# A four-layer graph network with experts: the neighbour tables become one stream of slots, and the last attention's score chain and row sums are rearranged

## The chip, the cores and the metric

The kernel runs on one core of one Trainium2 chip. The metric is the device time of one execution in microseconds (us). Five engines matter: TensorE (PE in the profile; PEld is its weight load), VectorE (DVE), ScalarE (ACT), GpSimd (POOL) and SyncE (SP), which only issues DMAs and waits.

## What is computed

3125 nodes carry 256 features; 100,000 directed edges (`src`, `dst`, a weight) form the main graph, and 65,536 others the gate graph. Four layers follow each other, each a graph part and a feed-forward part. Two of the graph parts gather rows by edge, and the change touches these two:

```python
# layer 3, graph part: attention with 8 heads of 32 features over the main graph
hp = (x @ W).reshape(n, 8, 32)
e = leaky_relu((hp * att_src).sum(-1)[src] + (hp * att_dst).sum(-1)[dst], 0.2)
ex = exp(e - segment_max(e, dst)[dst])
out = segment_sum(hp[src] * (ex / segment_sum(ex, dst)[dst])[..., None], dst)
# layer 1, gate: the same with 4 heads of 4 numbers over the gate graph (with own loops);
# its result picks 2 of 4 experts for each node
```

The feed-forward part of layer 3 has 8 experts (two products, 256 to 256, with a Gelu between them), of which each node takes 2; the kernel runs all 8 for all nodes and weighs them.

## The kernel before, in words

Nodes are sorted by in-degree and cut into 25 tiles of 128, deepest first; a node is a partition. `build_graphs` sorts the edges on the chip and writes for each graph a table in DRAM: for every tile a number of *slots*, each one source index for each of the 128 nodes. The table is made of blocks (8 slots in the main graph, 4 in the gate graph), and each tile begins with a block of its own, so a tile's depth is rounded up; there are at least 2 or 3 blocks. A node with fewer edges has index 8191 in its spare slots. From the degrees of the inputs the main table has 112 blocks of 8 and the gate table 92 blocks of 4; the depths of the main tiles are 55, 42, 40, 39, 38, 37, 36, 35, 34, 34, 33, 32, 32, 31, 31, 30, 30, 29, 28, 28, 27, 26, 25, then 23 and 20. The blocks are written by small DMAs, even tiles on SP's queue and odd ones on ScalarE's (L239), a fill on VectorE (L638 to L678) going ahead of them. ScalarE's queue also holds the `ranks` DMA (L275) between the main and the gate tables. VectorE ends the stage with `side.place` (L3102 to L3109). `count_neighbours` (L1176) and the attention of layer 2 read the main table too.

The last attention is `attend_heads_beside_experts` (tiles named `l3a_`), and its order is written out by hand. GpSimd gathers one slot per instruction (L2361): 128 rows of 264 numbers (256 features, 8 scores), into a ring of RING = 4 buffers of 8 slots. An index of 8191 is out of bounds and leaves the row in the buffer as it is, so VectorE fills all buffers with FLOOR once (L2504) and resets the scores of a buffer in every step (L2521). GpSimd waits for a buffer with `valued` and SP for the eight gathers (L2344), after which SP reads the next indices (L2326). SP's list begins with 4 index loads and the weights (L2331 to L2338).

One step on VectorE (`edges`) handles 8 slots: scores plus the node's own term (L2520), the reset (L2521), leaky relu (L2522), the running maximum over 9 columns (L2523), the difference (L2524), a copy of the maximum (L2526); then the **tree** that adds the 8 weighed rows of the *previous* step (L2542, L2543, L2544) and adds the sum to `acc` (L2545); then a wait for ScalarE's exponentials (L2385, in PSUM), `acc` times the correction (L2532), the weights' copy (L2533) and the product of the 8 rows by the weights (L2534). A tile is opened by two memsets (L2549, L2550), closed by a last tree, the division and the addition to `x` (L2559 to L2564). All four compute engines walk the same list, in which the experts' steps of the tiles before are cut in at two places of each tile, `at(0)` after the first step and `at(1)` before the last sum. TensorE's part there is, for one turn, eight products of 512 columns (L2455) and sixteen of 256 (L2465); ScalarE applies Gelu (L2399) and VectorE adds the result (L2644). When all tiles are done, the experts of the last ones remain, from 4925 us on.

The gate's attention, `attend_beside_experts` (`l1a_`), has the same form with rows of 24 numbers, units of 4 slots (one or two in a step, through a plan `steps_gate`, 5 register loads in a tile), gathers at L2763, ScalarE's exponentials at L2826, and a tail that stores by node and reads back by gate order (L2770).

## Time and profile before

| | us |
|---|---|
| median of 3 runs (5018.00 to 5023.16) | 5018.57 |
| the profiled execution: its own time | 5024.13 |
| its span | 5022.6 |
| graph stage | 0 to about 640 |
| gate attention (`l1a`) | 2088 to 2641 |
| last attention (`l3a`) | 3640 to 5023 |

The profiled execution has 1.5 us outside its span. Times of all rows are counted from the span's start. "Busy" counts an engine's instructions only; a releaser after "<-" names what ended the idle time before an instruction. "PEclk" is the share of full speed granted to TensorE, whose two levels are 1.2 and 2.4 GHz (0.5 and 1.0).

### The profile page before, as it was taken

How to read it: one execution, taken by the hardware profiler on the slowest of the kernel's cores; microseconds unless marked ns; L12 is line 12 of the kernel's file. 1: busy time of each engine (PE TensorE's matmuls, PEld its weight loads, DVE VectorE, ACT ScalarE, POOL GpSimd, SP SyncE). 2: the span in 40 equal slices, each digit the busy share in tenths (PEclk: the TensorE clock that was granted, in tenths of full speed). 3: DMA queues.
4: the chain of work that ended last, by engine and by line, in shares of the span. 5: the costliest groups of instructions: out<-in, count | busy, mean ns of one | idle time of the engine just before them, and what ended most of it. 6: DMA issues, size and time to landing. Idle time of an engine off the chain costs nothing. (4 is left out here: it accounts for less than half of the span.)

```text
span 5022.6 us, 65763 instructions
## 1 busy us (share of the span) xinstructions
PE 2807.6 (56%) x15279; PEld 2063.4 (41%) x15280; DVE 3201.6 (64%) x7839; ACT 1604.4 (32%) x2736; POOL 2048.8 (41%) x1991
## 2 busy tenths in 40 slices
PE   0531055698798695377862699869400133444447
PEld 0431054587686585355641244357300122222225
DVE  8886687687588656234436654452467777777774
ACT  0143033476476121144431444322201222222222
POOL 1136410200200152677761100026377777777771
PEclk9999999899899697588886799979755566667679
DMA  1412345543552323211214554432343333333220
GB/s 33 78 20 45 17 162 202 173 156 93 179 159 87 116 65 110 92 31 35 41 32 153 178 178 162 169 94 66 99 121 90 90 90 84 94 95 86 76 64 18
DMA packets 343310, 493.63 MB, mean 98 GB/s; under 512 B 172033, under 2 KB 259569, under 8 KB 341108
## 3 DMA queue, kind: packets, MB, share of 16 engines
q1 hardware_dynamic: 204434, 259.76, 16.7%
q0 software_dynamic: 87984, 182.34, 13.7%
q10 hardware_dynamic: 50738, 49.95, 3.1%
q14 instruction: 116, 0.95, 0.1%
q8 instruction: 38, 0.62, 0.1%
HBM read 376.26 MB, written 137.29 MB: 102 GB/s over the span
## 5 line engine op out<-in xcount | busy, mean ns | idle before, releaser
L2361 POOL DMA_INDIRECT l3a_got<-rows,l3a_idx x896 | 946.5, 1056 | 303.0 <-issue 274.5
L2455 PE MATMUL ps<-l3a_xt,l3a_w 128*128 128x512 f32 (+1 forms) x448 | 268.9, 764 | 629.8 <-ACT l3a_h L2399 629.8
L1673 PE MATMUL ps<-l0a_all_rows,l0a_w 128*128 128x257 f32 x2500 | 561.0, 385 | 37.8 <-DVE l0a_w L1782 37.5
L1673 PEld LDWEIGHTS ps<-l0a_all_rows,l0a_w 128*128 128x128 f32 x2500 | 473.9, 191 | 125.6 <-issue 56.7
L2763 POOL DMA_INDIRECT l1a_got<-rows,l1a_idx x384 | 382.8, 997 | 131.1 <-issue 127.2
L2083 PE MATMUL ps<-l2a_table,l2a_count 128*128 128x512 bf16 x1875 | 409.7, 381 | 38.1 <-ACT l2a_count L2008 38.1
L2455 PEld LDWEIGHTS ps<-l3a_xt,l3a_w 128*128 128x128 f32 x448 | 113.1, 278 | 764.5 <-issue 764.2
L2385 ACT ACT_TABLE_LOAD x99 | 127.0, 1283 | 769.0 <-DVEq L2525 769.0
L2083 PEld LDWEIGHTS ps<-l2a_table,l2a_count 128*128 128x128 bf16 x1875 | 184.0, 98 | 264.0 <-issue 46.6
L2786 PE MATMUL ps<-xt,l1w_w 128*128 x640 | 203.8, 477 | 158.0 <-ACT l1a_h L2842 113.0
L1602 ACT ACTIVATE l0a_low<-l0a_across,l0a_factors x600 | 252.0, 496 | 39.6 <-DVE l0a_w L1768 34.7
L2534 DVE TENSOR_TENSOR l3a_v<-l3a_got,ps 128x2048 f32<-128x2048 f32 x112 | 255.1, 2278 | 0.0
L2465 PE MATMUL ps<-l3a_w,l3a_h 128*128 128x256 f32 x800 | 200.9, 407 | 80.6 <-DVEq L2647 79.2
L1567 POOL DMA_DIRECT2D l0a_across<-l_per_tile x24 | 17.2, 718 | 517.4 <-ACT l0a_low L1602 437.6
L2786 PEld LDWEIGHTS ps<-xt,l1w_w 128*128 128x128 f32 x640 | 133.0, 211 | 225.5 <-issue 180.3
L2465 PEld LDWEIGHTS ps<-l3a_w,l3a_h 128*128 128x128 f32 x800 | 161.6, 205 | 128.6 <-issue 106.9
L1782 DVE TENSOR_TENSOR l0a_w<-l0a_w,l0a_held 128x1280 f32<-128x1280 f32 x130 | 193.0, 1486 | 13.2 <-DVE xt L1823 13.2
L2797 PE MATMUL ps<-l1w_w,l1a_h 128*128 128x256 f32 x800 | 181.5, 387 | 30.4 <-ACT l1a_h L2842 30.4
L1979 POOL DMA_DIRECT2D l2a_seen<-l2a_state x13 | 9.2, 707 | 413.0 <-DMA l2a_state<-l2a_seen 388.2
L2797 PEld LDWEIGHTS ps<-l1w_w,l1a_h 128*128 128x128 f32 x800 | 155.2, 194 | 53.4 <-issue 31.5
L1331 PE MATMUL ps<-count_hi,count_lo 64*128 64x25 bf16 x3360 | 126.9, 220 | 71.3 <-DVE count_hi L1405 69.9
L1331 PEld LDWEIGHTS ps<-count_hi,count_lo 64*128 64x128 bf16 x3360 | 118.6, 164 | 83.0 <-issue 83.0
(1002 smaller groups left out, 6522.3 us busy)
## 6 DMA issues: line engine op xcount, KB each, us to landing
l0a_held<-counts SPq DMA_DIRECT2D x130, 640.0 KB
counts<-count_held SPq DMA_DIRECT2D x13, 3200.0 KB
l2a_held<-counts SPq DMA_DIRECT2D x65, 640.0 KB, 3.9
l3a_got<-rows,l3a_idx POOLq DMA_INDIRECT x896
l_y<-l1a_y_sb ACTq DMA_DIRECT2D x20, 640.0 KB
l2a_table<-rows SPq DMA_DIRECT2D x16, 640.0 KB, 6.5
l2a_state<-l1a_fresh ACTq DMA_DIRECT2D x1, 9984.0 KB
l2a_seen<-l2a_state POOLq DMA_DIRECT2D x12, 768.0 KB, 6.0
```

The lines of the kernel that those rows point to most:

```text
L1331: ins = pe.matmul(ps[:, 2 * a + par, j * HI:(j + 1) * HI], lo[rows, a, :, j], hi[rows, a, :, j], start=True, stop=True)
L1602: ins = act.activation(low_at(n * Q + q, h), spread_of(n, 1, first), ACT.Copy, scale=factors[:, C, at:at + 1])
L1673: ins = pe.matmul(sums_of(n, k, D + 1), w[:, at, k * P:(k + 1) * P], all_rows[:, at, 1:RW], start=(at == 0), stop=(at == HI - 1))
L1782: dve.tensor_tensor(chunk(q), chunk(q), held_of(n, q), ALU.mult).then_inc(weighed, 1)
L2083: ins = pe.matmul(bank_of(b, g, k).rearrange("p o n -> p (o n)"), count[:, at, k * P:(k + 1) * P], table[:, part, at, :], start=(at == 0 a ...
L2361: pool.indirect_dma_start(out=got[:, at:at + RW], out_offset=None, in_=rows[:, :], in_offset=bass.IndirectOffsetOnAxis(ap=idx[:, a, k:k + ...
L2455: ins = pe.matmul(ps[:, m, 0:size * P], w1[:, x, k, m * P:(m + 1) * P], xt[:, 0:size, k, :], start=(k == 0), stop=(k == KT - 1))
L2465: ins = pe.matmul(ps[:, 2 + j // 2, (j % 2) * D:(j % 2 + 1) * D], h[:, x % 2, m, j * P:(j + 1) * P], w2[:, x, m, :], start=(m == 0), stop= ...
L2534: ch.add(dve.tensor_tensor(rows_v[:, :, :, 0:DH], buffer(b)[:, :, 0:D].rearrange("p s (h d) -> p s h d", h=H), p[:, 0:SLOTS, :].unsqueeze( ...
L2763: pool.indirect_dma_start(out=got[:, at:at + RW], out_offset=None, in_=rows[:, :], in_offset=bass.IndirectOffsetOnAxis(ap=idx[:, a, k:k + ...
L2786: ins = pe.matmul(ps[:, 2 * (m % 2) + q, 0:(hi - lo) * P], w1[:, x, k, m * P:(m + 1) * P], xt[:, bass.ds(i * C + lo, hi - lo), k, :], star ...
L2797: ins = pe.matmul(ps[:, 4 + j // 2, (j % 2) * D:(j % 2 + 1) * D], h[:, m, j * P:(j + 1) * P], w2[:, x, m, :], start=(m == 0 and j % 2 == 0 ...
```

## The change

Both tables become `table[P, columns]`, one *stream* of slots: a tile takes as many slots as its deepest node has edges (at least 24 in the main graph, 8 in the gate graph), and the next tile begins in the very next slot. Readers take octets of the stream; an octet at a border belongs to two tiles, is gathered once, and is handled by both, each adding a mask of FLOOR over the other's slots. Unused slots point to a row `c.N` that SP writes into DRAM (features 0, scores FLOOR), so the resets and the buffers' memsets go, and GpSimd waits for that row (`blank_in`). By the degrees, the main stream has 820 slots (26 rounds of 32) and the gate stream 321 (11 rounds); counted by tile, VectorE's steps become 127 in the main graph (7, 7, 6, 6, 5, 6, 5, 6, 5 in tiles 0 to 8; 74 in the other sixteen) and 65 in the gate graph (63 before).

The last attention makes the scores of an octet before it weighs the octet before that; ScalarE writes its exponentials to SBUF and copies those of the octet before to PSUM; TensorE adds the eight rows with eight products by the identity, each of 264 columns.

```diff
+def write_table(eng, s, odd, emptied=None):
+
+    eng.wait_ge(s.sized, 1)
+    n = eng.value_load(s.chunk_i[0:1, 0:1], min_val=1, max_val=s.chunks)
+    with eng.Fori(0, n) as k:
+        for half, (lo, hi) in enumerate(s.halves):
+            when(eng, c, s.filled, k * 2 + (half + 1))
+            with eng.Fori((lo + 1 - odd) // 2, (hi + 1 - odd) // 2) as h:
+                t = h * 2 + odd
+                n_units = eng.value_load(s.trips_i[0:1, bass.ds(t, 1)], min_val=1, max_val=s.whole_row)
+                to = eng.value_load(s.dest_i[0:1, bass.ds(t, 1)], min_val=0, max_val=s.columns - WIDE)
+                with eng.Fori(0, n_units) as u:
+                    eng.dma_start(s.table[:, bass.ds(to + u * SLOTS, SLOTS)],
+                                  s.ell[:, bass.ds(t, 1), bass.ds(SLOTS + u * SLOTS, SLOTS)].rearrange("p o s -> p (o s)")).then_inc(s.stored[odd], 16)
+        done = eng.value_load(s.wrote_i[0:1, odd:odd + 1], min_val=1, max_val=s.chunks * NT * s.whole_row)
+        when(eng, c, s.stored[odd], done * 16)
+        with eng.Fori(0, (NT + 1 - odd) // 2) as h:
+            t = h * 2 + odd
+            at = eng.value_load(s.last_i[0:1, 0, bass.ds(t, 1)], min_val=1, max_val=WIDE)
+            to = eng.value_load(s.last_i[0:1, 1, bass.ds(t, 1)], min_val=0, max_val=s.columns - WIDE)
+            eng.dma_start(s.table[:, bass.ds(to, SLOTS)],
+                          s.ell[:, bass.ds(t, 1), bass.ds(at, SLOTS)].rearrange("p o s -> p (o s)")).then_inc(s.closed, 16)
+        if emptied is not None:
+            when(eng, c, s.closed, k * (16 * NT) + 16 * NT)
+            eng.sem_inc(emptied, 1)
...
+        sp.wait_ge(blank, 2)
+        sp.dma_start(rows[c.N:c.N + 1, :], nobody[:, :]).then_inc(blank_in, 16)
...
+        pool.wait_ge(blank_in, 16)
+        with pool.Fori(0, rounds) as q:
             for a in range(RING):
...
-                when(pool, c, valued, q * (2 * RING) + (2 * a + 2))
+                when(pool, c, freed, q * RING + (a + 1))
...
+        def weights(o):
 
             act.wait_ge(shifted, 1)
             act.sem_clear(shifted)
-            act.activation(p, d[:, :, :], ACT.Exp).then_inc(exped, 1)
-
-        def tile(t, b0, b1, at):
-            weights()
+            act.activation(kept(o), d[:, :, :], ACT.Exp).then_inc(exped, 1)
+
+        def lay(o):
+
+            act.wait_ge(released, 1)
+            act.sem_clear(released)
+            act.activation(p, kept(o), ACT.Copy).then_inc(laid, 1)
+
+        def tile(t, begins, ends, at):
+            first, last = begins // SLOTS, ends // SLOTS
+            weights(first)
+            weights(first + 1)
+            lay(first)
             at(0)
-            with act.Fori(b0 + 1, b1) as b:
-                weights()
+            with act.Fori(first + 2, last + 1) as o:
+                weights(o)
+                lay(o - 1)
+            lay(last)
...
+        def sums(o):
+            pe.wait_ge(valued, 1)
+            pe.sem_clear(valued)
+            rows_now = weighed_rows(o)
+            for k in range(ADDED):
+                ins = pe.matmul(totals, c.ident[:, :], rows_now[:, k, :, :].rearrange("p h d -> p (h d)"),
+                                start=(k == 0), stop=(k == ADDED - 1))
+            ins.then_inc(summed, 1)
+
+        def tile(t, begins, ends, at):
+            sums(begins // SLOTS)
             at(0)
+            with pe.Fori(begins // SLOTS + 1, ends // SLOTS + 1) as o:
+                sums(o)
...
+        def scores_of(t, o, row, opening):
+
+            when(dve, c, arrived, o + 1)
             er = c.er[:, bass.ds(t * 8, H)].unsqueeze(1).broadcast_to([P, SLOTS, H])
-            ch(dve.tensor_tensor(e[:, 0:SLOTS, :], scores, er, ALU.add))
-            ch.add(dve.tensor_scalar(scores, e[:, 0:SLOTS, :], 0.0, FLOOR, ALU.mult, ALU.add))
+            ch(dve.tensor_tensor(e[:, 0:SLOTS, :], buffer(o)[:, :, D:RW], er, ALU.add))
+            if row is not None:
+                ch(dve.tensor_tensor(e[:, 0:SLOTS, :], e[:, 0:SLOTS, :], mask_of(masks, row, H), ALU.add))
             ch(dve.scalar_tensor_tensor(e[:, 0:SLOTS, :], e[:, 0:SLOTS, :], SLOPE, e[:, 0:SLOTS, :], ALU.mult, ALU.max))
             ch(dve.tensor_reduce(top[:, :], e[:, :, :].rearrange("p s h -> p h s"), AX, ALU.max))
+            if not opening:
+                dve.wait_ge(exped, 1)
+                dve.sem_clear(exped)
             ch(dve.tensor_tensor(d[:, :, :], e[:, :, :], top[:, :].unsqueeze(1).broadcast_to([P, SLOTS + 1, H]), ALU.subtract))
             dve.sem_inc(shifted, 1)
             ch.add(dve.tensor_copy(e[:, SLOTS, :], top[:, :]))
+        def values_of(o, opening, closing):
+
+            rows_now = weighed_rows(o)
+            if closing is not None:
+                dve.wait_ge(exped, closing)
+                dve.sem_clear(exped)
+            dve.wait_ge(laid, 1)
+            dve.sem_clear(laid)
+            ch.add(dve.tensor_copy(rows_now[:, :, :, DH], p[:, 0:SLOTS, :]))
+            ch.add(dve.tensor_tensor(rows_now[:, :, :, 0:DH], buffer(o)[:, :, 0:D].rearrange("p s (h d) -> p s h d", h=H),
+                                     p[:, 0:SLOTS, :].unsqueeze(3).broadcast_to([P, SLOTS, H, DH]), ALU.mult))
+            ch.join()
+            dve.sem_inc(released, 1)
             if not opening:
                 add_sums()
-
-            dve.wait_ge(exped, 1)
-            dve.sem_clear(exped)
-            ch.add(dve.tensor_tensor(acc[:, :, :], acc[:, :, :], spread(p[:, SLOTS, :], DH + 1), ALU.mult))
-            ch.add(dve.tensor_copy(rows_v[:, :, :, DH], p[:, 0:SLOTS, :]))
-            ch.add(dve.tensor_tensor(rows_v[:, :, :, 0:DH], buffer(b)[:, :, 0:D].rearrange("p s (h d) -> p s h d", h=H),
-                                     p[:, 0:SLOTS, :].unsqueeze(3).broadcast_to([P, SLOTS, H, DH]), ALU.mult))
-            ch.join()
-            dve.sem_inc(valued, 2)
+                ch(dve.tensor_tensor(acc[:, :, :], acc[:, :, :], spread(kept_last(o), DH + 1), ALU.mult))
+            dve.sem_inc(valued, 1)
         def add_sums():
 
-            rows = rows_v
-            ch(dve.tensor_tensor(rows[:, 0:4, :, :], rows[:, 0:4, :, :], rows[:, 4:8, :, :], ALU.add))
-            ch(dve.tensor_tensor(rows[:, 0:2, :, :], rows[:, 0:2, :, :], rows[:, 2:4, :, :], ALU.add))
-            ch(dve.tensor_tensor(rows[:, 0, :, :], rows[:, 0, :, :], rows[:, 1, :, :], ALU.add))
-            ch(dve.tensor_tensor(acc[:, :, :], rows[:, 0, :, :], acc[:, :, :], ALU.add))
-
-        def tile(t, b0, b1, at):
+            dve.wait_ge(summed, 1)
+            dve.sem_clear(summed)
+            ch(dve.tensor_tensor(acc[:, :, :], by_head(totals), acc[:, :, :], ALU.add))
+
+        def tile(t, begins, ends, at):
             ch.restart()
             ch.add(dve.memset(e[:, SLOTS, :], START))
             ch.add(dve.memset(acc[:, :, :], 0.0))
             ch.join()
-            edges(t, b0, True)
+            first, last = begins // SLOTS, ends // SLOTS
+            scores_of(t, first, begins % SLOTS, True)
+            scores_of(t, first + 1, None, False)
+            values_of(first, True, None)
+            dve.sem_inc(freed, 1)
+            ch.restart()
             at(0)
-            with dve.Fori(b0 + 1, b1) as b:
-                edges(t, b, False)
+            with dve.Fori(first + 2, last) as o:
+                ch.restart()
+                scores_of(t, o, None, False)
+                values_of(o - 1, False, None)
+                dve.sem_inc(freed, 1)
+            ch.restart()
+            scores_of(t, last, SLOTS + ends % SLOTS, False)
+            values_of(last - 1, False, 1)
+            dve.sem_inc(freed, 1)
+            ch.restart()
+            values_of(last, False, None)
```

In the gate's attention a step always takes 8 slots, adds a mask, and needs 2 register loads in a tile; its reset (L2945) goes too. In the fill some 12 operations on one row of 25 numbers and two copies of 8 slots are added for each graph, and the plan for the gate (L680 to L703) goes.

## Rows read from the trace of the kernel before

**Rows 1.** The page's share of each engine and the clock over 40 slices.
```profile
PE 2807.6 (56%) x15279; PEld 2063.4 (41%) x15280; DVE 3201.6 (64%) x7839; ACT 1604.4 (32%) x2736; POOL 2048.8 (41%) x1991
...
PEclk9999999899899697588886799979755566667679
```

**Rows 2.** Windows of the last attention: busy (count) per engine, PEclk, DMA share, GB/s.
```profile
3670.00:3900.00 230.00, 13.45 (x47) 10.66 (x47) 163.96 (x345) 26.12 (x47) 178.13 (x171) 0.51 0.34 88
...
4500.00:4880.00 380.00, 162.88 (x459) 97.11 (x460) 288.66 (x636) 100.30 (x130) 277.68 (x263) 0.70 0.30 77
...
4925.00:5023.00 98.00, 76.90 (x285) 52.09 (x284) 28.69 (x87) 20.76 (x29) 7.78 (x8) 0.92 0.03 10
```

**Rows 3.** Groups of instructions, 3640 to 5023 us: busy, mean ns, idle before, releasers.
```profile
L2361 POOL DMA_INDIRECT l3a_got<-rows,l3a_idx x896 | 946.5, 1056 | 303.0 <-issue 274.5 <-DVEq L2537 20.8 <-DVEq L2505 7.7
...
L2534 DVE TENSOR_TENSOR l3a_v<-l3a_got,ps 128x2048 f32<-128x2048 f32 x112 | 255.1, 2278 | 0.0
...
L2542 DVE TENSOR_TENSOR l3a_v<-l3a_v 128x1056 f32<-128x1056 f32 x112 | 140.7, 1256 | 3.2 <-DVE l3a_v L2534 0.4
```

**Rows 4.** The waits of the last attention, 3660 to 4920 us: total, times, longest.
```profile
DVE l3a_e L2520 <- SPq L2344: 85.3, 26, 16.5
...
DVE l3a_acc L2532 <- ACT ps L2385: 34.4, 24, 1.8
```

**Rows 5.** Timeline of one step, 4316 to 4325 us: start, duration, engine, instruction.
```profile
4316.23 0.22 DVE L2520 TENSOR_TENSOR l3a_e<-l3a_got,er 128x64 f32 x1 [0.94 <-DVE l3a_v L2534]
...
4317.16 0.23 DVE L2524 TENSOR_TENSOR l3a_d<-l3a_e,l3a_top 128x72 f32<-128x72 f32 x1
4317.54 0.17 DVE L2526 COPY l3a_e<-l3a_top 128x8 f32<-128x8 f32 x1
4317.55 1.28 ACT L2385 ACT_TABLE_LOAD   x1 [6.63 <-DVEq L2525]
...
4318.40 1.34 POOL L2361 DMA_INDIRECT l3a_got<-rows,l3a_idx  x1 [0.30 <-issue]
4318.85 0.23 ACT L2385 ACTIVATE ps<-l3a_d 128x72 f32<-128x72 f32 x1
...
4320.11 0.43 DVE L2545 TENSOR_TENSOR l3a_acc<-l3a_v,l3a_acc 128x264 f32<-128x264 f32 x1
...
4321.16 2.28 DVE L2534 TENSOR_TENSOR l3a_v<-l3a_got,ps 128x2048 f32<-128x2048 f32 x1
...
4324.36 0.23 DVE L2520 TENSOR_TENSOR l3a_e<-l3a_got,er 128x64 f32 x1 [0.92 <-DVE l3a_v L2534]
```

**Rows 6.** Timeline: L2549, which opens tiles 0, 9, 12 and 13, and the last add.
```profile
3652.13 0.07 DVE L2549 MEMSET l3a_e<- 128x8 f32 x1 [1.81 <-DMA l3p_vec<-in_L_gnn_att_dst_dram]
...
4184.79 0.07 DVE L2549 MEMSET l3a_e<- 128x8 f32 x1 [1.77 <-DMA l3p_vec<-in_L_gnn_att_dst_dram]
...
4340.49 0.07 DVE L2549 MEMSET l3a_e<- 128x8 f32 x1 [1.53 <-DVE x L2564]
...
4387.24 0.07 DVE L2549 MEMSET l3a_e<- 128x8 f32 x1 [4.72 <-DMA l3p_vec<-in_L_gnn_att_dst_dram]
...
4922.08 0.43 DVE L2564 SCALAR_TENSOR_TENSOR x<-l3a_flat,x 128x256 f32 x1 [0.16 <-DVE l3a_flat L2562]
```

**Rows 7.** Timeline, TensorE: output matmuls at the low and the high clock.
```profile
4011.39 2.04 PE L2465 MATMUL ps<-l3a_w,l3a_h 128*128 128x256 f32 x4 [1.93 <-DVEq L2647]
...
4124.94 3.62 PE L2465 MATMUL ps<-l3a_w,l3a_h 128*128 128x256 f32 x16
```

**Rows 8.** Gate attention, 2088 to 2645 us: the gathers' group.
```profile
L2763 POOL DMA_INDIRECT l1a_got<-rows,l1a_idx x384 | 382.8, 997 | 131.1 <-issue 127.2 <-DVEq L2961 3.9
```

**Rows 9.** End of the graph stage: table writes, a copy's wait, the closing operation.
```profile
L239 SPq DMA_DIRECT2D table_main<-graphs_main_ell x59: 343/344/570, 466.5 to 545.0; - x59
...
555.10 0.56 DVE L664 COPY graphs_five<-xt 128x768 int32<-128x768 int32 x1 [17.94 <-DMA xt<-entries_gate,graphs_gate_at_i]
...
637.52 1.88 DVE L3109 COPY_PREDICATED wt<-graphs_set_mask,graphs_set_w_now 128x256 f32<-128x256 int32 x4
```

More of the change, by code:

```diff
@@ L134, in __init__ @@
         self.last_entry = entries.shape[0] - 1
-        (self.slots, self.least), self.steps = layout, steps
-        self.whole_row = WIDE // self.slots
-        self.blocks = table.shape[0] // (P * self.slots)
-        self.trash = self.blocks - c.NT - self.whole_row
+        self.whole_row = WIDE // SLOTS
+        self.columns = table.shape[1]
+        self.trash = self.columns - WIDE - 2 * SLOTS * c.NT
         self.chunks = -(-edges // WIDE)
@@ L1181, in count_neighbours @@
     assert PIECES * PIECE == HI
-    UNITS = WIDE // SLOTS
-    blocks = table.shape[0] // (P * SLOTS)
-    most = PAIRS * (blocks // UNITS)
+    columns = table.shape[1]
+    most = PAIRS * (columns // WIDE)
     with stage(nc, name) as st:
@@ L2290, in attend @@
             def attend(t, *halves):
-                b0 = eng.value_load(base_row[0:1, bass.ds(t, 1)], min_val=0, max_val=blocks - 2)
-                b1 = eng.value_load(base_row[0:1, bass.ds(t + 1, 1)], min_val=2, max_val=blocks - 1)
-                tile(t, b0, b1, lambda half: steps(halves[half]))
+                begins, ends = stream.bounds(eng, t)
+                tile(t, begins, ends, lambda half: steps(halves[half]))
             def steps(listed):
@@ L2339, in _ @@
                     sp.dma_start(b2[:, :], b_out).then_inc(weights_in, 16)
-                with sp.Fori(0, (total + (RING - 1)) // RING) as q:
+                with sp.Fori(0, rounds) as q:
                     for a in range(RING):
@@ L2502, in _ @@
                 dve.memset(warmed[:, :], 0.0).then_inc(warm, 1)
-                for a in range(RING):
-                    ch(dve.memset(buffer(a), FLOOR))
-                    dve.sem_inc(valued, 2)
+                dve.memset(nobody[:, 0:D], 0.0).then_inc(blank, 1)
+                dve.memset(nobody[:, D:RW], FLOOR).then_inc(blank, 1)
+                dve.sem_inc(freed, RING)
+                dve.sem_inc(released, 1)
+                fill_masks(dve, ch, c, masks)
                 dve.sem_inc(added, 1)
@@ L2663, in _, with attend_beside_experts @@
                 ch.restart()
-def attend_beside_experts(nc, c, name, table, base_row, step_rows, rows, own_rows, bias, tiny, place, agg, ahead, y, state):
+def attend_beside_experts(nc, c, name, table, base_row, rows, own_rows, bias, tiny, place, agg, ahead, y, state):
     H, DH = 4, 4
@@ L2679, in attend_beside_experts @@
     turns = c.NT // C
-    blocks = table.shape[0] // (P * UNIT)
+    stream = Stream(c, table, base_row)
     TURN_AT = [(t, t) for t in range(turns)] + [(turns + 4 * r + j, turns + 3 * r + n) for r in range((c.NT - turns) // 4) for n, j in enumerate((0, 1, 3))]
@@ L2971, in tile @@
-                    u1 = dve.value_load(step_rows[0:1, 3, bass.ds(t, 1)], min_val=1, max_val=blocks)
-                    with dve.Fori(0, alone) as i:
-                        edges(b0 + i, u0 + i, UNIT)
+                    begins, ends = stream.bounds(dve, t)
+                    edges(begins // SLOTS, begins % SLOTS)
                     beside()
-                    with dve.Fori(0, pairs) as i:
-                        edges(b0 + alone + i, u1 + i * 2, 0)
+                    with dve.Fori(begins // SLOTS + 1, ends // SLOTS + 1) as o:
+                        dve.sem_inc(freed, 1)
+                        edges(o, closing_row(ends, o))
```

343 lines of the change are left out of this document (161 added, 182 removed).

## The prediction

> **What bounds the kernel now.** I read the page's shares first [rows 1]: no engine is busy for more than 64% of the span, so only a view by stage helps. The table is used in the gate's attention (2088 to 2641 us) and in the last attention (3640 to 5023 us), and each has its own bound.
>
> The last attention has two. The windows [rows 2] show GpSimd busy for 178 of the first 230 us; with some 0.30 us between two gathers, 171 gathers fill 178 + 171 x 0.30 = 229 us. GpSimd sets the pace there. Between 4500 and 4880 us it issues 263 gathers where 380 us had room for some 280: it now waits for buffers. The mean gather costs 1.056 us and, from the "issue" idle time, 274.5 / 896 = 0.31 us [rows 3]; 8 of them make 10.9 us for an octet. A step of VectorE takes 8.13 us when it doesn't wait, from one L2520 to the next [rows 5]. A tile costs VectorE the work around the steps too, so deep tiles are bound by GpSimd and flat ones by VectorE. The waits fit: 85.3 us for arrivals (L2520 <- SPq) and only 34.4 us for ScalarE [rows 4]. By tiles [rows 6], tiles 0 to 8 take 4184.8 - 3652.1 = 532.6 us with 48 octets (11.1 us each, GpSimd's pace), and tiles 9 to 24 take 4922.5 - 4184.8 = 737.7 us with 64 octets. Without waits 64 x 8.13 = 520 us of that are steps, which leaves 217 us, or 13.6 us a tile, for opening, closing and expert work. Tile 12 (four octets) shows it alone: 46.75 us, or 32.5 + 14.2. From 4925 us on nothing is gathered, and that tail stays.
>
> In the gate's attention 384 gathers take (382.8 + 131.1) / 384 = 1.34 us each with nearly no wait for VectorE (3.9 us) [rows 8]: GpSimd alone is the bound, and it is so from the first gather to the last.
>
> **The change, part by part.**
>
> *Fewer gathers.* The gate goes from 384 to 11 x 32 = 352. 32 x 1.30 (0.997 + 0.30 of idle) = -42 us; VectorE gets two steps more and steps of full width, but had slack. The blank row's DMA delays the first gather by some 1.5 us, and a few last steps come late behind expert work: **-38 us**, bounds -42 and -25. In the last attention 896 become 832; where GpSimd is the bound this gives 64 x 1.36 = -87 us, and the gathers beside the tree get short too (one is 1.34 us beside L2543 against 1.00 elsewhere [rows 5]; the mean of 1.056 says 896 x 0.056 = 50 us in all). So GpSimd's own floor falls by some 135 us, to 832 x 1.30 = 1082 us. That can only be harvested if VectorE keeps up.
>
> *The step on VectorE.* I price it by the timeline [rows 5]. Gone: the reset, 0.11 us of start-to-start time, and three adds of the tree, from 4317.71 (end of L2526) to 4320.11 (start of L2545), 2.40 us. L2545 stays, reading PSUM. The new cost: today the chain on ScalarE (table load 1.28, exponential 0.23, ending at 4319.08) lies beside the tree, which ends at 4320.5. Without the tree nothing covers it. In the new order ScalarE does the exponential of octet o and only then the copy of octet o-1, so VectorE, although it is one octet ahead, waits for the whole chain: from 4317.71 to 4319.08, then a copy (priced as the exponential, 0.23) and two handovers, to about 4319.6. That is +1.9 us. The register work for two buffers and three more waits: +0.1 (0 to 0.4; I take the low part because such work fits beside the 2.28 us product). The step: 8.13 - 0.11 - 2.40 + 1.9 + 0.1 = **7.6 us**.
>
> The Trainium skill ("ScalarE: Activation LUTs", section "What ACT_TABLE_LOAD costs") gives a switch 1283 ns and a drain of 1380 ns on top. The row shows the load at 1.28 us, begun 0.16 us after L2524's end, and the exponential 0.02 us after the load, so no drain is seen; by the page's total some 77 loop steps would cost 106 us more.
>
> *More steps.* 127 for 112: octets at borders are handled twice, 53 for 48 in tiles 0 to 8, and 74 for 64 in the others.
>
> *Around the steps.* Each tile gains two masks (0.22 each, as L2520) and waits for TensorE at its end: the last octet's sums start only when its product is done, and the sums before them may not be through. TensorE needs for eight products of 264 columns what it needs for 16 instructions of the output matmuls: 3.62 us at the high clock, and at the low one, by four in 2.04 us, 7 to 8 us [rows 7]. At the high clock the two waits of a closing come to some 3.0 us, at the low to 6; TensorE is granted 0.5 to 0.7 of full speed in this stage [rows 2], so I take 4.0. Against it: the opening's exponential now hides behind the second octet's scores (-1.5, the wait at an opening today, 34.4 / 24 on average [rows 4]), and the last octet waits for a copy alone (-1.5). Together +1.4, so 15.0 us a tile for 13.6. Within the steps, a sum at the low clock (7 to 8 us) is longer than the 6 us until it is needed; that is not in the middle case.
>
> Tiles 9 to 24: 74 x 7.6 + 16 x 15.0 = 802 us for 738: **+64**. Tiles 0 to 8: 53 x 7.6 = 403 us of steps and 9 x 15.0 = 135, less some 15 because the first five tiles have little expert work: 523 us for 532.6, **-10**; GpSimd's pace (356 slots x 1.30 = 463 us) is below that, so it no longer decides. The last attention: **+54 us**. Bounds: with sums always at the high clock and 0.3 us a step less, some -20; with all at the low clock, +130.
>
> TensorE's sums also enter its queue ahead of expert work. ScalarE and TensorE now walk in step with VectorE: behind TensorE's wait for `valued` stand expert products, which VectorE's L2644 needs. Their slack is large (a turn's bursts have ten times that in a tile), so nothing for it in the middle.
>
> The Trainium skill ("SBUF — State Buffer", the box on the "DVE blocks DMA" trap) says that certain VectorE operations lock GpSimd out of writing descriptors. The longer gather beside L2543 agrees; the new correction of `acc` has two operands in SBUF and may do the same for 0.43 us, where GpSimd has slack now.
>
> *Graph stage.* Its end is VectorE's `side.place`, at 639.4 us [rows 9]. Each queue writes one more DMA for every tile (13 on SP, 12 on ScalarE, some 1 to 1.5 us each with two register loads) after a wait for its own writes, but 10 full octets fewer. The `ranks` DMA of ScalarE comes some 15 us later; today, its traffic and VectorE's wait of 17.9 us for gathers end together at 555 us. So these may swap their order: VectorE's wait could shrink by up to 10 us and SP's last writes could end the stage at about 642 us. **+3 us**, bounds -7 and +15. The fill's new one-row operations (14 x 0.2 us for each graph) are in that. The count's table fetches become simpler: **-1 us**.
>
> **Sum** against the profiled execution's own 5024.1 us: 3 - 1 - 38 + 54 = +18, giving 5042; the median of the runs is 5.5 us below that execution, so 5036.6, which I round to **5036 us**. A measurement of this kernel can tell about 0.2% from no change, 10 us: same is 5008.5 to 5028.6.
>
> **Rivals.**
>
> (a) *TensorE stays at the high clock* because the sums keep it busy. In their favour: its clock is 0.92 where it is busy for 77 of 98 us, and 0.51 where it is so for 13 of 230 [rows 2], and the sums add 127 x 3.6 us at least. Closing costs 1 us less, each step 0.2 less, and the first tiles come to GpSimd's pace: the last attention comes to -20 to +10, total 4962 to 4990. This is the other side: faster. It decides once a sum in the loop takes under 6 us and closings under 3.
>
> (b) *The chain is hidden after all, and GpSimd stays the bound*: the step would be under 6 us. Then the gain is what the gathers give: -87 - 50 and the last wait, with the gate's -38: about 4860. Against it stands the order on ScalarE, which the diff leaves no way around, and the table load in each loop pass [rows 5]. It holds only if that load is gone.
>
> (c) *The low clock decides*: sums of 7 us in each step and behind expert bursts of 5 to 9 us. Then the last attention costs +110 to +130: 5095 to 5115. For it: a clock of 0.51 in tiles 0 to 3; against: a TensorE that is busy nearly all the time isn't left at the low clock in any window.
>
> (d) *The stream doesn't shorten the gate's attention*, since full-width steps with the mask and expert work make VectorE the bound. VectorE is far from it: 63 steps and the rest leave GpSimd 3.9 us of waiting [rows 8]. It would cost 20 us: 5056.
>
> **Chances.** The forecast (VectorE bound, mixed clock; 5015 to 5060) 0.45; (a) 0.27; (b) 0.06; (c) 0.13; (d) 0.09. Range for 8 in 10: 4958 to 5098; it leaves out (b) and the upper half of (c). The likeliest case's own range is 5010 to 5062. Faster by over 0.2% (under 5008.5): (a), (b) and a little of the forecast, 0.35. Within 0.2%: 0.19. Slower: 0.46.
>
> **What would show it.** The gathers: 352 at the gate's line and the stage 38 us shorter; 832 at the last attention's, mean near 1.00 us for 1.056, with real waits for VectorE ("<- DVEq") in place of 20.8 us. A step of VectorE of 7.6 us with an idle time of 1.9 us before the weights' copy, released by ScalarE, in each loop step. A wait for TensorE of 1 to 3 us before the closing add. TensorE's clock in the stage between 0.6 and 0.8. Tiles 9 to 24 at 800 us and tiles 0 to 8 at 523 us. I am wrong if the waits for arrivals (85.3 us now) stay as they are, if the table load isn't in each pass, or if VectorE waits for sums inside the loop by more than 1 us a step.

## The result and the profile after

The changed kernel takes 5123.0 us (median of 8 runs, 5118.0 to 5130.4) against 5018.9 us (8 runs, 5016.8 to 5025.2) of the kernel before: the ratio is 1.0206, 95% interval 1.0195 to 1.0217. It is 104 us slower. The forecast was 5036 us, with 5098 us as the upper end.

The page of the changed kernel, engines and granted clock:

```profile
PE 3290.9 (64%) x17311; PEld 2475.5 (48%) x17312; DVE 3014.3 (59%) x7503; ACT 1620.8 (32%) x2872; POOL 1897.0 (37%) x1895
...
PEclk9999999899898796698967999788678888898889
```

Against [rows 1] GpSimd and VectorE are busy for less time and TensorE for 483 us more. In the last fifth of the span the clock digits are 8 and 9 where they were mostly 6 and 7. The two engines that bound the kernel do less work and the kernel takes longer, so the time went into waits.

By stages, counting from the first instruction of one stage to that of another: the graph stage ends 8.7 us later, and after the count 4.7 are left; up to the gate's attention 2.2 of them are won back. The gate's attention with what follows it up to layer 2 takes 703.0 us where it took 704.0. Layers 2 up to the last attention take 848.2 us in both. The last attention takes 1477.5 us for 1381.9: +95.6. The sum, 4.7 - 2.2 - 1.0 + 95.6 = 97.1 us, is the difference of the two spans. The medians differ by 104 us because the profiled execution of the kernel before was 5.3 us above its median and that of the changed one 1.7 below.

How much such a stage time is worth, the other traces tell. The changed kernel's code up to the gate's attention is the same in eleven of them; that point is reached at 2087.5 to 2093.1 us. The kernel before reaches it at 2088.5 us in its own trace and at 2078.3 us in that of e10_before_ahead, so the 2.5 us of difference up to there could as well be 10. The stage of the gate's attention repeats within 0.4 us. The last attention, unchanged in e4_gate_nomask and e7_gate_ahead, takes 1483.3 and 1487.5 us there for the 1477.5 above, but only 1381.9 and 1382.3 in the two traces of the kernel before.

The tiles of the last attention in the timeline of VectorE (L2619 opens a tile, L2648 ends one; they answer to [rows 6]):

```profile
3649.89 0.07 DVE L2619 MEMSET l3a_e<- 128x8 f32 x1 [6.69 <-DMA l3p_vec<-in_L_gnn_att_dst_dram]
...
4195.37 0.07 DVE L2619 MEMSET l3a_e<- 128x8 f32 x1 [1.75 <-DMA l3p_vec<-in_L_gnn_att_dst_dram]
...
5012.34 0.44 DVE L2648 SCALAR_TENSOR_TENSOR x<-l3a_flat,x 128x256 f32 x1 [0.16 <-DVE l3a_flat L2646]
```

Tiles 0 to 8 take 545.5 us for 532.7 (+12.8), tiles 9 to 24 take 817.4 for 737.7 (+79.7), and the tail behind them 106.9 for 100.1 (+6.8). The first tile opens 3.7 us sooner after the stage's start, since the memsets of the buffers are gone.

The windows of that stage, columns as in [rows 2]:

```profile
3670.00:3900.00 230.00, 123.56 (x403) 94.31 (x404) 119.16 (x275) 28.05 (x68) 168.08 (x168) 0.76 0.42 99
...
4500.00:4880.00 380.00, 267.47 (x947) 194.12 (x946) 213.06 (x506) 90.75 (x148) 217.21 (x216) 0.88 0.30 77
```

The groups of instructions there:

```profile
L2395 POOL DMA_INDIRECT l3a_got<-rows,l3a_idx x832 | 838.1, 1007 | 515.6 <-issue 252.6 <-DVEq L2626 246.3 <-DVEq L2633 14.5
L2480 PE MATMUL ps<-l3a_v,ident 128*128 x2032 | 608.1, 464 | 475.5 <-DVEq L2609 475.4
...
L2602 DVE TENSOR_TENSOR l3a_v<-l3a_got,ps 128x2048 f32 x127 | 290.5, 2288 | 0.6 <-issue 0.6
```

GpSimd's gathers behave as forecast: 832, mean 1.007 us for 1.056 [rows 3], since no tree runs beside them (with a tree on VectorE again the mean is 1.085 us in e3_tree and 1.066 in e11_stream_old_step). The product (L2602) costs what it did. TensorE's sums (L2480) take 608.1 us, 4.8 us an octet, at a granted clock nearer the high level: 0.76 and 0.88 in the two windows, for 0.51 and 0.70.

The waits of the stage, which answer to [rows 4]:

```profile
POOL l3a_got L2395 <- DVEq L2626: 246.3, 24, 16.1
DVE l3a_v L2601 <- ACT ps L2427: 170.2, 125, 2.0
...
DVE l3a_acc L2615 <- PE ps L2480: 115.9, 64, 4.4
...
DVE l3a_e L2581 <- SPq L2377: 46.9, 9, 20.4
```

GpSimd waits 246 us for buffers, where that was 20.8. The bound is VectorE in all tiles but the first, in which six of its nine waits for arrivals lie (44.6 of the 46.9 us). VectorE itself waits 170 us for ScalarE (125 times) and 116 us for TensorE's sums (64 times): 94 us of these at the two sums that close each tile, 22 us in the 77 other steps. One step of the loop in the timeline, for [rows 5]:

```profile
4316.35 0.22 DVE L2581 TENSOR_TENSOR l3a_e<-l3a_got,er 128x64 f32 x1 [0.72 <-DVE x L2728]
...
4317.67 0.20 DVE L2591 COPY l3a_e<-l3a_top 128x8 f32<-128x8 f32 x1
4317.81 1.28 ACT L2421 ACT_TABLE_LOAD   x1 [4.68 <-DVEq L2590]
...
4319.11 0.26 ACT L2421 ACTIVATE l3a_p_kept<-l3a_d 128x72 f32 x1
4319.28 0.22 ACT L2427 ACTIVATE ps<-l3a_p_kept 128x72 f32 x1
...
4319.81 0.27 DVE L2601 COPY l3a_v<-ps 128x64 f32 x1 [1.94 <-ACT ps L2427]
4320.02 2.29 DVE L2602 TENSOR_TENSOR l3a_v<-l3a_got,ps 128x2048 f32 x1
...
4322.56 0.43 DVE L2615 TENSOR_TENSOR l3a_acc<-ps,l3a_acc 128x264 f32<-128x264 f32 x1 [0.25 <-DMA done<-l0e_y,l0e_giving]
...
4323.15 0.43 DVE L2608 TENSOR_TENSOR l3a_acc<-l3a_acc,l3a_p_kept 128x264 f32<-128x264 f32 x1 [0.16 <-DVE l3a_acc L2615]
...
4324.70 0.23 DVE L2581 TENSOR_TENSOR l3a_e<-l3a_got,er 128x64 f32 x1 [1.11 <-DVE l3a_acc L2608]
```

From one L2581 to the next it is 8.35 us, with no wait for TensorE in it. Between L2591 and the copy L2601 VectorE idles for 1.94 us: the table load (ACT_TABLE_LOAD, ahead of the function that needs it) begins only when VectorE has signalled, then come the exponential and the copy. This load stands in 68 of the 77 passes of ScalarE's loop. The nine without it are those of tiles 0 and 2, and in tile 2 VectorE idles at that place for 0.7 to 0.8 us only. Behind the product stand the add from PSUM (L2615) and the correction (L2608), each of which can start only when the one before has ended: 4.68 us from the product's start to the next step, where it was 3.20.

### The profile page after: what moved, and what is told of

The parts are those of the page before. It is cut to its first block and busy times, and to the rows that moved or that the text cites. A ratio compares the mean times of both kernels' runs of the same rounds, so it can differ in the third digit from the quotient of the medians.

```text
span 5119.7 us, 71839 instructions
## 1 busy us (share of the span) xinstructions
PE 3290.9 (64%) x17311; PEld 2475.5 (48%) x17312; DVE 3014.3 (59%) x7503; ACT 1620.8 (32%) x2872; POOL 1897.0 (37%) x1895
## 5 line engine op out<-in xcount | busy, mean ns | idle before, releaser
L2395 POOL DMA_INDIRECT l3a_got<-rows,l3a_idx x832 | 838.1, 1007 | 515.6 <-issue 252.6
L2480 PE MATMUL ps<-l3a_v,ident 128*128 x2032 | 608.1, 464 | 475.5 <-DVEq L2609 475.4
L2480 PEld LDWEIGHTS ps<-l3a_v,ident 128*128 128x128 f32 x2032 | 462.9, 233 | 618.2 <-issue 521.4
L2844 POOL DMA_INDIRECT l1a_got<-rows,l1a_idx x352 | 351.3, 998 | 157.9 <-issue 117.2
L2421 ACT ACT_TABLE_LOAD x90 | 115.5, 1283 | 720.6 <-DVEq L2590 720.6
L2602 DVE TENSOR_TENSOR l3a_v<-l3a_got,ps 128x2048 f32 x127 | 290.5, 2288 | 0.6 <-issue 0.6
L2514 PE MATMUL ps<-l3a_xt,l3a_w 128*128 128x512 f32 (+1 forms) x448 | 182.9, 551 | 7.7 <-ACT l3a_h L2446 7.7
L2524 PE MATMUL ps<-l3a_w,l3a_h 128*128 128x256 f32 x800 | 183.7, 382 | 3.6 <-DVEq L2731 3.6
```

The lines of the kernel that those rows point to most:

```text
L2395: pool.indirect_dma_start(out=got[:, at:at + RW], out_offset=None, in_=rows[:, :], in_offset=bass.IndirectOffsetOnAxis(ap=idx[:, a, k:k + ...
L2480: ins = pe.matmul(totals, c.ident[:, :], rows_now[:, k, :, :].rearrange("p h d -> p (h d)"), start=(k == 0), stop=(k == ADDED - 1))
L2514: ins = pe.matmul(ps[:, m, 0:size * P], w1[:, x, k, m * P:(m + 1) * P], xt[:, 0:size, k, :], start=(k == 0), stop=(k == KT - 1))
L2524: ins = pe.matmul(ps[:, 2 + j // 2, (j % 2) * D:(j % 2 + 1) * D], h[:, x % 2, m, j * P:(j + 1) * P], w2[:, x, m, :], start=(m == 0), stop= ...
L2602: ch.add(dve.tensor_tensor(rows_now[:, :, :, 0:DH], buffer(o)[:, :, 0:D].rearrange("p s (h d) -> p s h d", h=H), p[:, 0:SLOTS, :].unsqueez ...
L2844: pool.indirect_dma_start(out=got[:, at:at + RW], out_offset=None, in_=rows[:, :], in_offset=bass.IndirectOffsetOnAxis(ap=idx[:, a, k:k + ...
```

## The experiments

All edits are to the changed kernel unless said. "Tiles" means the time from the opening of tile 0 to the last tile's end in the trace: 1270.4 us before, 1362.9 us after the change.

**e1_order** swaps ScalarE's two instructions, and VectorE allows the copy one wait earlier.

```diff
 with act.Fori(first + 2, last + 1) as o:
-    weights(o)
     lay(o - 1)
+    weights(o)
```

> Change against the changed kernel: ScalarE copies octet o-1 to PSUM before it makes the exponentials of octet o, and VectorE allows that copy already when it has seen the exponentials of o-1. Nothing is left out. Theory A (VectorE's own path sets the pace and the exposed chain on ScalarE, 170 us of waits, is the largest part of it): those waits nearly vanish, a loop step goes from 8.35 to about 6.4 us, and after GpSimd's pace has taken its share back the kernel is 100 to 130 us faster than the changed one: about 5000 us, at or below the kernel before. Theory B (TensorE's sums, 116 us of waits, are the true limit): what ScalarE's wait gives back goes into the wait for the sums, less than 50 us are gained: above 5070 us.

Measured: 5077.3 us, ratio to the kernel before 1.0127 (1.0110 to 1.0144; all ratios are to the kernel before), tiles 1322.8 us, a loop step 7.7 us without waits for sums or arrivals. The wait for ScalarE fell to 108.7 us only, the one for TensorE rose from 115.9 to 129.5. By its bound ("less than 50 us") theory B was right, but the timeline of a step shows that the test was not clean:

```profile
4319.33 0.23 DVE L2589 TENSOR_TENSOR l3a_d<-l3a_e,l3a_top 128x72 f32<-128x72 f32 x1 [0.18 <-DMA l1a_got<-rows,l1a_idx]
...
4319.46 1.28 ACT L2427 ACT_TABLE_LOAD   x1 [7.22 <-DVEq L2587]
...
4320.76 0.23 ACT L2427 ACTIVATE ps<-l3a_p_kept 128x72 f32 x1
4320.92 0.25 ACT L2421 ACTIVATE l3a_p_kept<-l3a_d 128x72 f32 x1
4321.30 0.27 DVE L2598 COPY l3a_v<-ps 128x64 f32 x1 [1.43 <-ACT ps L2427]
```

The load of the function table now stands before the *copy* (L2427), in 68 passes again. It goes with the first activation of the loop's body, here the copy and there the exponential, and still lies behind the wait for VectorE.

**e2_onerow** leaves out seven of the eight rows in TensorE's sums.

```diff
-G, ADDED = 4, SLOTS
+G, ADDED = 4, 1
```

> Leaves out: TensorE adds only the first of the eight weighed rows of each octet (2 instructions for 16). Theory A: the waits for the sums (115.9 us) go, the chain on ScalarE stays as it is: 80 to 116 us faster than the changed kernel, about 5010 to 5040 us, with TensorE's clock in the last attention falling back to about 0.65. Theory B' (the sums cost nothing on the path, VectorE's step alone counts): less than 30 us.

Measured: 5026.6 us (one run), tiles 1270.8 us, 92 us less. The wait for sums is 4.1 us and the one for ScalarE unchanged at 170.5: theory A's sizes hold, and B' is out. The granted clock over the tiles fell from 0.85 to 0.65, as theory A said. The sums' duration costs 92 us on VectorE's path.

**e3_tree** puts VectorE's tree back between scores and weighing, and takes the sums off TensorE.

```diff
 def values_of(o, opening, closing):
+    if not opening:
+        add_sums(o - 1)
...
+def add_sums(o):
...
+    ch(dve.tensor_tensor(rows[:, 0:4, :, :], rows[:, 0:4, :, :], rows[:, 4:8, :, :], ALU.add))
+    ch(dve.tensor_tensor(rows[:, 0:2, :, :], rows[:, 0:2, :, :], rows[:, 2:4, :, :], ALU.add))
+    ch(dve.tensor_tensor(rows[:, 0, :, :], rows[:, 0, :, :], rows[:, 1, :, :], ALU.add))
...
```

> Undoes one part: VectorE's tree of three adds is back, placed between the scores of octet o and the weighing of octet o-1, and TensorE adds nothing. The stream, the masks and the scores one step ahead stay. Theory A: a loop step becomes 8.35 - 1.95 (the tree covers the chain on ScalarE) + 2.4 = 8.8 us, and the waits for the sums (116 us) and at each tile's end go: 40 to 80 us faster than the changed kernel, 5045 to 5085 us. Rival (the sums on TensorE are worth their price): slower than the changed kernel, above 5130 us.

Measured: 5230.0 us, ratio 1.0436 (1.0418 to 1.0453), tiles 1477.7 us. My expectation was wrong by sign, and the rival held: the sums on TensorE are worth their price within this arrangement. The loop step, L2578 to L2578, with the tree's first add L2611 and the weights' copy L2600 in it:

```profile
4323.57 0.23 DVE L2578 TENSOR_TENSOR l3a_e<-l3a_got,er 128x64 f32 x1 [1.13 <-DVE l3a_acc L2606]
...
4325.31 1.26 DVE L2611 TENSOR_TENSOR l3a_v<-l3a_v  x1 [0.25 <-issue]
...
4328.79 0.27 DVE L2600 COPY l3a_v<-ps 128x64 f32 x1 [0.31 <-DMA l1a_got<-rows,l1a_idx]
...
4332.85 0.23 DVE L2578 TENSOR_TENSOR l3a_e<-l3a_got,er 128x64 f32 x1 [0.86 <-DVE l3a_acc L2606]
```

It is 9.28 us, and not 8.8. The tree with its last add takes 3.48 us from L2611 to L2600; the chain on ScalarE is covered (of the 170.2 us of waits at the weights' copy 17.1 are left), but two trees at each tile's end cover nothing. Against [rows 5] this step does the same operations without a reset and takes 1.15 us more: being one octet ahead, with two buffers for the rows and the correction moved behind the product, has its own price. How the 1.15 us divide among these was not tried; e11_stream_old_step, below, prices them together.

**e4_gate_nomask** leaves the mask out of the gate's attention.

```diff
-ch(dve.tensor_tensor(e[:, 0:SLOTS, :], e[:, 0:SLOTS, :], mask_of(masks, row, H), ALU.add))
```

> Leaves out: the mask in the gate's attention, so that octets at borders count the neighbours' slots too; the last attention is that of the changed kernel. Theory G1 (in the gate's attention VectorE's chain of dependent operations has become the bound, and the mask with its register work, 0.8 us in 40 loop steps and 0.4 in 25 openings, is a large part of what was added): the stage is 20 to 38 us shorter, gathers back to 1.30 us apart. Theory G2 (the expert turns on TensorE and ScalarE set the stage's length): under 5 us.

**e7_gate_ahead** adds, in the gate's attention, an early exponential at the top of ScalarE's loop:

```diff
 with act.Fori(begins // SLOTS + 1, ends // SLOTS + 1) as o:
+    act.wait_ge(spun, 1)
+    act.sem_clear(spun)
+    act.activation(ahead_of[:, :], c.ones[:, 0:1], ACT.Exp).then_inc(spun, 1)
     exponentials()
```

> The early one-column exponential in the gate's attention alone; the last attention is that of the changed kernel. Theory G1 (VectorE's chain of dependent operations is the bound there, and ScalarE's table load in 40 loop passes is 1.28 us of each): the stage is 20 to 38 us shorter than in the changed kernel, until GpSimd's gathers, 1.30 us apart, are the bound again. Theory G2 (expert turns set the length): under 5 us.

Measured, the stage up to layer 2: 703.0 us changed, 679.9 without the mask (5106.1 us in all, one run), 683.8 with the early exponential (5110.8 us, one run); the second gain, 19.2 us, lies just under the 20 to 38 that G1 gave. The whole gained less, 17 and 12 us, as the untouched last attention was longer in both traces. Two edits that touch neither a gather nor an expert turn each take some 20 us off, so G2 is out and G1 holds: VectorE's path had become the bound, for much of the stage. The gather group of the changed kernel there shows it, beside the two VectorE lines with the largest idle times within the step:

```profile
L2844 POOL DMA_INDIRECT l1a_got<-rows,l1a_idx x352 | 351.3, 998 | 157.9 <-issue 117.2 <-DVEq L3046 40.7
...
L3031 DVE TENSOR_TENSOR l1a_v<-l1a_got,l1a_p 128x128 f32<-128x128 f32 x65 | 19.1, 294 | 94.0 <-ACT l1a_p L2907 94.0
...
L3022 DVE TENSOR_TENSOR l1a_e<-l1a_e,l1a_masks 128x32 f32<-128x32 f32 x65 | 12.8, 197 | 29.2 <-DVE l1a_e L3021 29.2
```

GpSimd waits 40.7 us for VectorE, where it was 3.9 [rows 8]. From the first gather to the last it is 493.9 us for 500.1, though there are 32 fewer: 1.41 us from one to the next for 1.31. That is 1.34 without the mask and 1.36 with the early exponential, so neither edit alone brings back the old pace; both together were not run. The wait for ScalarE is not new (87.6 us before). What is new is the mask, and VectorE's slack has shrunk: it waited 137 us for arrivals before and still waits 79. One loop step in the timeline:

```profile
2347.77 0.19 DVE L3021 TENSOR_TENSOR l1a_e<-l1a_got,l1a_self_all 128x32 f32<-128x32 f32 x1 [0.76 <-DVE l1a_y_sb L3003]
...
2348.56 0.19 DVE L3022 TENSOR_TENSOR l1a_e<-l1a_e,l1a_masks 128x32 f32<-128x32 f32 x1 [0.60 <-DVE l1a_e L3021]
...
2349.61 1.28 ACT L2907 ACT_TABLE_LOAD   x1 [0.42 <-DVEq L3026]
...
2351.45 0.29 DVE L3031 TENSOR_TENSOR l1a_v<-l1a_got,l1a_p 128x128 f32<-128x128 f32 x1 [1.69 <-ACT l1a_p L2907]
...
2353.57 0.19 DVE L3021 TENSOR_TENSOR l1a_e<-l1a_got,l1a_self_all 128x32 f32<-128x32 f32 x1 [0.94 <-DVE l1a_both L3040]
```

It takes 5.80 us for operations of 0.2 to 0.4 us each: 0.79 from L3021 to the mask L3022, of which 0.60 is idle (0.20 in a tile's first step, where the kernel's formula for the mask's row is shorter), and 1.84 from the table load to L3031.

**e5_load_ahead** is the same early exponential in the last attention, in the changed order.

> Adds one instruction to the changed kernel: at the top of ScalarE's loop over octets in the last attention an exponential of one column, whose result nobody reads, ahead of the wait for VectorE. Nothing is left out. Theory L (the function table is loaded again before the first activation of each loop pass, behind the wait, and those 1.28 us lie on VectorE's path): VectorE's wait for the weights falls from 1.95 to about 0.7 us a loop step, the load is seen early in the step, and the kernel is 50 to 90 us faster than the changed one, 5035 to 5075 us. Rival (the load is not what VectorE waits for, or it is made anyway before the real exponential): under 10 us.

Measured: 5078.4 us (one run), tiles 1318.3 us. The wait for ScalarE fell from 170.2 to 91.3 us, and from 1.94 to 0.77 us in a loop step, as theory L said. The kernel became 44.6 us faster, a little less than its 50 to 90, because the wait for TensorE rose by 33 us, to 148.6.

**e6_order_ahead** is e1_order with that exponential.

> The order of e1_order (copy of octet o-1 ahead of the exponentials of o) with the early one-column exponential of e5_load_ahead. Theory L: in e1_order the load only moved to the copy, 1.28 us of the chain stayed; now the wait for the weights vanishes in the loop. 77 loop steps by 1.3 us: 60 to 100 us below e1_order (5077 us) less what goes into waits for TensorE's sums: 5000 to 5040 us. Theory B (TensorE's sums catch whatever is gained): above 5055 us.

Measured: 5048.2 us (one run), tiles 1289.0 us, 29 us below e1_order (34 in the tiles) and between the two theories' bounds. Its waits:

```profile
DVE l3a_acc L2621 <- PE ps L2486: 170.6, 70, 6.1
...
DVE l3a_v L2604 <- ACT ps L2430: 20.8, 28, 1.4
```

ScalarE's chain is gone, a loop step without a wait for sums takes 6.45 us, and the sums now cost 170.6 us. Both theories were half right. The chain was on the path: the waits for ScalarE fell by 149 us against the changed kernel. Half of that came back, 55 us as waits for TensorE's sums (all of it inside the loop, where they went from 22 to 82) and 20 us as waits for arrivals.

**e8_both** is e6_order_ahead and e7_gate_ahead together.

> e6_order_ahead and e7_gate_ahead together. Theory A with L and G1: the gains add up, 120 to 160 us below the changed kernel: 4965 to 5005 us, which is below the kernel before. Theory B: not below 5025 us.

Measured: 5022.7 us (10 runs), ratio 1.0008 (0.9999 to 1.0018): the same as the kernel before. That is 18 us above theory A's range and 2 us below the 5025 us that theory B did not allow, so neither holds as written, and B was nearer. The gate's stage takes 683.7 us for 704.0 before, the last attention 1398.8 for 1381.9.

**e9_bf16** is e8_both with weighed rows and identity in bfloat16, which lowers the sums' precision.

```diff
-rows_v = sb("v", [P, 2, SLOTS, H, DH + 1])
+rows_v = sb("v", [P, 2, SLOTS, H, DH + 1], BF16)
...
-ins = pe.matmul(totals, c.ident[:, :], rows_now[:, k, :, :].rearrange("p h d -> p (h d)"),
+ins = pe.matmul(totals, ident_b[:, :], rows_now[:, k, :, :].rearrange("p h d -> p (h d)"),
```

> e8_both, with the weighed rows and the identity in bfloat16, so that a sum takes TensorE 8 instructions of one pass for 16; the sums are of lower precision, nothing is left out. Theory B, as it stands after e1_order and e6_order_ahead (the waits for TensorE's sums, 168 us in e8_both, have become the largest stall on VectorE's path): they fall to under 40 us; TensorE's turn at a tile's end is no longer in the way. 80 to 130 us below e8_both: 4890 to 4940 us, with GpSimd's gathers close to their own pace. Rival (the waits move to the experts' results or to arrivals): not below 4985 us.

Measured: 4911.0 us, ratio 0.9789 (0.9772 to 0.9805), tiles 1174.3 us: faster than both kernels. A sum takes 1.1 to 2.0 us. Its waits:

```profile
DVE l3a_e L2589 <- SPq L2379: 89.1, 25, 19.6
...
POOL l3a_got L2397 <- DVEq L2635: 67.5, 18, 9.1
...
DVE l3a_acc L2624 <- PE ps L2488: 20.6, 17, 2.8
```

The sums cost 20.6 us, GpSimd waits 67.5 us for buffers, and VectorE waits for arrivals again as it did before the change [rows 4]. That the sums were VectorE's largest stall in e8_both (168.1 us) is shown, and the gain of 112 us came by making them shorter: VectorE's own work with the rows did not get cheaper, its copy of the weights takes 0.44 us for 0.27 and the product 2.37 for 2.29.

**e10_before_ahead** is the kernel *before* with the early exponential in the last attention.

> The kernel before, with the early one-column exponential at the top of ScalarE's loop in the last attention alone. Theory L (in the kernel before the chain on ScalarE lies beside VectorE's tree, so its length costs nothing in the loop): within 5 us of the kernel before. Rival (the load of the function table cost the kernel before something as well): 20 us or more faster.

Measured: 5014.6 us, ratio 0.9998 (0.9989 to 1.0008). In its loop the chain cost the kernel before nothing; the change uncovered it.

**e11_stream_old_step** keeps the stream and gives the last attention the old step back (one buffer of rows, tree, exponentials straight to PSUM, no sums on TensorE).

```diff
-scores_of(t, first, begins % SLOTS, True)
-scores_of(t, first + 1, None, False)
-values_of(first, True, None)
+edges(t, first, begins % SLOTS, True)
 dve.sem_inc(freed, 1)
...
-with dve.Fori(first + 2, last) as o:
...
+with dve.Fori(first + 1, last) as o:
+    edges(t, o, None, False)
     dve.sem_inc(freed, 1)
...
+edges(t, last, SLOTS + ends % SLOTS, False)
```

> Undoes the rearrangement of the last attention alone: its step is that of the kernel before (scores, tree over the octet before, weighing of the same octet, no sums on TensorE), while the stream of slots, the masks, the shared octets and the missing resets stay, and the gate's attention is the changed one. Nothing is left out. Theory S (the stream itself costs VectorE more than it saves GpSimd: 15 more steps by some 8.0 us = 120 us, less what GpSimd's pace gives in tiles 0 to 8): the tiles of the last attention take about 1350 us for 1270, the whole 5100 to 5125 us, so that the rearrangement by itself was worth about nothing. Rival R (the rearrangement is what costs, the stream is free as GpSimd has less to do): within 15 us of the kernel before, 5005 to 5035 us.

Measured: 5120.7 us, ratio 1.0200 (1.0183 to 1.0217), tiles 1368.2 us. Theory S holds. The step, from one L2575 to the next, is 8.11 us, as before the change but for the reset:

```profile
4320.59 0.23 DVE L2575 TENSOR_TENSOR l3a_e<-l3a_got,er 128x64 f32 x1 [0.72 <-DVE x L2703]
...
4328.70 0.23 DVE L2575 TENSOR_TENSOR l3a_e<-l3a_got,er 128x64 f32 x1 [0.98 <-DVE l3a_v L2590]
```

So the stream, with its masks and its octets handled twice, accounts for the whole loss, 98 us in the tiles. The rearrangement of the last attention is worth nothing that can be told: 1362.9 us against 1368.2, where the same last attention took 1368.7 and 1371.9 us in e4_gate_nomask and e7_gate_ahead. e3_tree shows why. It has the tree on VectorE too, but is one octet ahead, with two buffers and ScalarE's extra copy, and takes 1477.7 us. Being ahead costs 110 us in the tiles, and the sums on TensorE win 115 back.

## Why the prediction was wrong

Two of its steps failed, and both in the same direction: the gather saving in the gate's attention, and the price of a step in the last attention.

*What bounds the kernel.* Right for the last attention before the change, GpSimd in deep tiles and VectorE in flat ones (24 of its 26 waits for arrivals lie in tiles 0 to 8), and the gathers became as short as I said. VectorE became the bound, as forecast.

*The gate's attention: -38 us, measured -1.* This is the first step that failed. I took GpSimd's 3.9 us of waiting and VectorE's low busy share for slack, and said that VectorE "had slack". The gathers start 1.5 us later, as I said, but 352 of them take only 6.2 us less than 384 did, and the stage's rest behind the last one 3.7 us more. The mask, its address and full-width steps filled the slack: VectorE's path is made of short dependent operations and waits, at which it is idle most of the time and yet late. That was rival (d), to which I gave 0.09, with "VectorE is far from it" as the reason; it cost 37 us where I had priced 20. e4_gate_nomask and e7_gate_ahead each give some 20 of the 37 back; whether the two together give all of it is open.

*The step: 7.6 us, measured 8.35.* This is the second step that failed, and the last attention's +54 became +95.6. The exposed chain was right (1.9 forecast, 1.94 measured), though I expected the table load in each loop pass and it stands in 68 of 77. Wrong was the rest: I let the correction of `acc` keep its old cost, where it had run into the product's start. Behind the product, the add and the correction and the start of the next step take 4.68 us for 3.20, of which L2545 and L2532 had taken 0.92 before: +0.56. Some 0.2 is register work and handovers beyond my +0.1; that is what remains, and no run takes it apart.

*Tiles 9 to 24: +64, measured +79.7; tiles 0 to 8: -10, measured +12.8; the tail: 0, measured +6.8.* In tiles 9 to 24 the 42 loop passes are 0.75 us dearer each, 31 us, and the rest of a tile 1.0 us cheaper than I had it, 16 us. Tile 0 alone takes 97.5 us for 80.9. It is opened 2.2 us sooner, its last octet arrives 6.4 us later (the first gather starts 3.0 us later, half of it because the stage does, the rest with the blank row to wait for), and the closing with two sums in a row takes 8 us more than the old one: at the end of a tile that is bound by arrivals, nothing hides it. The longer tail goes with TensorE's part in the walk and not with the length of the sums: it is 101.0 us in e3_tree and e11_stream_old_step, where TensorE adds nothing, and 106.5 with one row in e2_onerow. Why is open.

*TensorE's sums.* I had them cost 4.0 us at a tile's end and nothing in the loop. At the tiles' ends the waits are 93.7 us for the 100 that 25 x 4.0 makes, and 22.2 are in the loop; the size was right. But the reason that I gave for a cost, the low clock, was not: TensorE is granted 0.76 to 0.88, as rival (a) had it, and the kernel was slower all the same. (Four times the 2.04 us of [rows 7] is 8.2 and not "7 to 8"; it didn't matter.) A sum takes 3.7 to 3.8 us when TensorE has just worked, and 5.3 to 6.9 in all 31 cases behind an idle stretch of over 5 us:

```profile
4313.77 6.88 PE L2480 MATMUL ps<-l3a_v,ident 128*128 x16 [8.57 <-DVEq L2609]
...
4327.81 3.72 PE L2480 MATMUL ps<-l3a_v,ident 128*128 x16
```

Some sums also stand behind an expert's burst, which the middle case left out. Rival (c) had named such waits, with a clock of about 0.5 and +110 to +130 us; the last attention came below that, by another way.

*Graph stage: +3, measured +8.7, with -4.0 in the count.* The -4.0 is no gain: the count takes 285.4 and 282.0 us in the two traces of the kernel before and 280.0 to 284.3 in those of the changed one. The end of the graph stage lies at 641.2 and 637.4 us before and at 646.9 to 649.9 after. SP's closing writes, in the timeline of its queue, end the stage now and not `side.place` [rows 9]:

```profile
625.57 17.85 SPq L254 DMA_DIRECT2D table_gate<-graphs_five  x9
645.54 1.21 SPq L351 DMA_DIRECT2D table_gate<-graphs_empty  x2
```

Nine of the thirteen take 17.9 us, 2.0 us each, where I had 1 to 1.5.

*The rules.* No drain shows at the table loads here either. At a true switch, from the exponential's table to Gelu's (L2446), the load begins 0.05 us after the copy before it has ended, and Gelu 0.02 us after the load:

```profile
4310.30 0.22 ACT L2427 ACTIVATE ps<-l3a_p_kept 128x72 f32 x1
4310.57 1.28 ACT L2446 ACT_TABLE_LOAD   x1
4311.87 1.27 ACT L2446 ACTIVATE l3a_h<-ps,l3a_b 128x512 f32<-128x512 f32 x2
```

So the traces agree with the 1283 ns and speak against the total that the Trainium skill gives ("ScalarE: Activation LUTs", "What ACT_TABLE_LOAD costs"). The gathers beside the new correction of `acc` could not matter, since GpSimd had 246 us to spare.

*The sum.* With the measured stage differences it is 4.7 - 2.2 - 1.0 + 95.6 = +97 where I had +18: 37 us of the miss are the gate's attention, 42 us the last one. The forecast's case, VectorE bound, came true, and its time did not: 5123 us lies above its own 5062 and above all rivals, because none of them had both misses at once.

## What to carry to other kernels

Sharing partly filled blocks between neighbours saves transfers, but each border is then worked on twice: count the steps added on the engine next in line (here 15 to 112) before the transfers saved (64 of 896). An engine with a busy share of 42% (VectorE in the gate's attention) can be the bound: add up its path, waits for partners included, and not its busy time. When long work leaves an engine, ask what it had covered; a table load that was free beside a tree became 1.2 us of most steps.

## What the runs showed of the hardware that I had not expected

ScalarE's table load stands before the first activation of a loop's body, whatever that activation is: it moved from the exponential to the copy in e1_order, 1.28 us either way, though nothing inside the loop needs another table. It is not in every loop: 68 of the 77 passes have it, and none in tiles 0 and 2, whatever the order in the body. One exponential of one column at the top of the body takes the load off the path (0.20 us for it), and was worth 45 us in e5_load_ahead's tiles and 19 us in the gate's stage.

The eight products of a sum, sixteen instructions of 264 columns in fp32, take TensorE 3.7 to 3.8 us straight behind other work and up to 6.9 us after a pause, although the mean granted clock of the tiles is 0.85: a mean granted clock doesn't price a burst that follows a wait.
